# The first attention's values: weights stationary and transposed back, instead of doubled tokens stationary

## The diff under test

The values are projected like q and k: new jobs `vt` with the weights stationary and a half's 296 token columns moving, one for each half and each 128 features. ScalarE copies each result to `v1T`, every image's tokens written twice by one instruction (a broadcast read of PSUM). A value job then is four transposes of 74 stationary columns (two images, two feature chunks), into the same PSUM layout as before; its reader on ScalarE is as it was. The arrays of doubled tokens and `x1_pairs` are gone. The jobs are in another order, with value jobs between the two q/k pairs of a set, and in other banks; the value product and denominators of the first block wait for fewer of the reads.

```diff
--- before.py
+++ after.py
@@ -137,8 +137,7 @@
         wqlo = sbuf(proj, "wqlo", [P, 5, KC, D], F32R, "right")
         x1hi = sbuf(proj, "x1hi", [P, KC, TP], F32R, "right")
         x1lo = sbuf(proj, "x1lo", [P, KC, TP], F32R, "right")
-        x1hi2 = sbuf(proj, "x1hi2", [P, KC, B, 2, S], F32R, "right")
-        x1lo2 = sbuf(proj, "x1lo2", [P, KC, B, 2, S], F32R, "right")
+        v1T = sbuf(proj, "v1T", [P, KC, B, 2, S], F32, "right")
         wo = sbuf(first, "wo", [P, KC, D])
         biasb = sbuf(first, "biasb", [R, 2, D])
         tok = ExitStack()
@@ -237,7 +236,7 @@
         out_done = sem("out_done")
         names = """pool_setup ident_ready bias_ps bias_sb wabs tot_ps wscale clip_t tern_pre tern_ready sq_done msq_ready rrms_ready
             qpar dqs_ready amaxed yround_ready qb_ready qT_ps proj_ps h0_ready lnv_ready rstd_ready xhat_ready x1T_ps x1hi_ready
-            x1lo_ready x1_twice wqhi_ready wqlo_ready w2hi_ready w2lo_ready act_read rope_t proj1_ps qT2_sb
+            x1lo_ready wqhi_ready wqlo_ready w2hi_ready w2lo_ready act_read rope_t proj1_ps qT2_sb
             s_ps exp_ready en_ready en_late_ready pv_ps den_ps rden_ready yT_ready yT_pad op_ps h0b_ready h1_ready x2T_ps x2hi_ready
             x2lo_ready qk2_ps qk2_ready gate_ps ez_ready gchain onehot_ready gtop_ready gates_ready onehot_ps maskT_ready pads_ready
             s2_ps sc_ready sub_ready e2_ready schain sum_ready rs_ready p2_ready pt_ps pv2_ps ptb_ready vehi_ready velo_ready ve_ps
@@ -265,16 +264,23 @@
         def qk_set(hf, c):
             return [("qk", hf, c, kind) for kind in range(4)]
 
-        PJ = qk_set(0, 0) + qk_set(0, 1) + [("v", m, 0, 0) for m in range(NV // 2)] + qk_set(1, 0)
-        PJ += [("v", m, 0, 0) for m in range(NV // 2, NV)] + qk_set(1, 1)
-        NPJ, NEARLY = len(PJ), KC * 4
-        PJB = [6, 7, 0, 1] + [2, 3, 4, 5] + [6, 7, 0, 1] + [2, 3, 4, 5] + [6, 7, 0, 1] + [6, 7, 4, 5]
+        def v_turned(hf):
+            return [("vt", hf, c, 0) for c in range(KC)]
+
+        def v_jobs(*pairs):
+            return [("v", m, 0, 0) for m in pairs]
+
+        PJ = qk_set(0, 0) + qk_set(0, 1) + v_turned(0) + qk_set(1, 0)[:2] + v_jobs(0) + qk_set(1, 0)[2:] + v_jobs(1)
+        PJ += v_turned(1) + v_jobs(2, 3) + qk_set(1, 1)[:2] + v_jobs(4, 5, 6, 7) + qk_set(1, 1)[2:]
+        NPJ, NEARLY = len(PJ), KC * 4 + KC
+        PJB = [6, 7, 0, 1] + [2, 3, 4, 5] + [6, 7] + [0, 1] + [6] + [2, 3] + [7] + [4, 5] + [6, 7] + [4, 5]
+        PJB += [0, 1, 2, 3] + [6, 7]
         PJPREV = [max([m for m in range(n) if PJB[m] == PJB[n]], default=-1) for n in range(NPJ)]
         QSTEPS = 5
 
         def act_reads(n):
 
-            return len([j for j in PJ[:n + 1] if j[0] == "v" or j[3] % 2 == 0])
+            return len([j for j in PJ[:n + 1] if j[3] % 2 == 0])
 
         def rope_reads(n):
 
@@ -573,7 +579,11 @@
                 if what == "qk" and kind % 2:
                     return
                 act.wait_ge(sm["proj1_ps"], n + 1)
-                if what == "qk":
+                if what == "vt":
+                    ins = act.activation(v1T[:, c, a * B // 2:(a + 1) * B // 2],
+                                         bcast(ps[:, PJB[n], 0:HALF].rearrange("p (i s) -> p i s", s=S), 2, 2),
+                                         ACT.Copy)
+                elif what == "qk":
                     if n == 0:
 
                         act.wait_ge(sm["qb_ready"], G)
@@ -631,13 +641,6 @@
                 x1_hi(g)
                 w2_hi(g - 2)
 
-            def x1_pairs(hf):
-                tc, im = slice(hf * HALF, (hf + 1) * HALF), slice(hf * B // 2, (hf + 1) * B // 2)
-                for once, twice in ((x1hi, x1hi2), (x1lo, x1lo2)):
-                    src = once[:, :, tc].bitcast(F32).rearrange("p c (i s) -> p c i s", s=S)
-                    for p_ in range(2):
-                        act.activation(twice[:, :, im, p_], src, ACT.Copy).then_inc(sm["x1_twice"], 1)
-
             def exps(b, kind):
 
                 if kind == 0 and b >= 2:
@@ -656,10 +659,6 @@
 
             for n in range(NPJ):
                 proj_read(n)
-                if n == 2:
-                    x1_pairs(0)
-                elif n == 6:
-                    x1_pairs(1)
 
             def ve_hi(u):
                 act.wait_ge(ve_in[u % NVR], 16 * (u // NVR + 1))
@@ -1158,7 +1157,7 @@
 
             def bank_free(m):
 
-                if PJ[m][0] == "v" or PJ[m][3] % 2 == 0:
+                if PJ[m][3] % 2 == 0:
                     pe.wait_ge(sm["act_read"], act_reads(m))
                 if PJ[m][0] == "qk":
                     pe.wait_ge(sm["rope_t"], rope_reads(m))
@@ -1177,18 +1176,18 @@
                     pe.wait_ge(sm["h0_ready"], G)
                 else:
                     qT_there(G - 1)
-                if what == "qk":
+                if what != "v":
                     for k in range(KC):
-                        wb, tc, col = WB[kind], slice(a * HALF, (a + 1) * HALF), slice(c * P, (c + 1) * P)
+                        wb, tc, col = WB[kind] if what == "qk" else 4, slice(a * HALF, (a + 1) * HALF), slice(c * P, (c + 1) * P)
                         ins = split3(pe, ps[:, PJB[n], 0:HALF], wqhi[:, wb, k, col], wqlo[:, wb, k, col],
                                      x1hi[:, k, tc], x1lo[:, k, tc], k == 0, k == KC - 1)
                 else:
-                    pe.wait_ge(sm["x1_twice"], 4 * (2 * a * 2 // B + 1))
+                    pe.wait_ge(sm["act_read"], act_reads(PJ.index(("vt", 2 * a * 2 // B, KC - 1, 0))))
                     for ii in range(2):
                         for k in range(KC):
-                            xh, xl = (x[:, k, 2 * a + ii].rearrange("p a s -> p (a s)") for x in (x1hi2, x1lo2))
-                            ins = split3(pe, ps[0:2 * S, PJB[n], ii * D:(ii + 1) * D], xh, xl,
-                                         wqhi[:, 4, k], wqlo[:, 4, k], k == 0, k == KC - 1)
+                            i, o = 2 * a + ii, ii * D + k * P
+                            ins = pe.transpose(ps[0:2 * S, PJB[n], o:o + P],
+                                               v1T[:, k, i].rearrange("p a s -> p (a s)"), cst[:, 0:P])
                 ins.then_inc(sm["proj1_ps"], 1)
 
             for what, n in START:
@@ -1238,8 +1237,8 @@
 
             def attend(b):
                 if b < 2:
-                    pe.wait_ge(sm["act_read"], act_reads(NPJ - 1))
-                    pe.wait_ge(sm["rope_t"], rope_reads(NPJ - 1))
+                    pe.wait_ge(sm["act_read"], act_reads(NPJ - 1 if b else NPJ - 3))
+                    pe.wait_ge(sm["rope_t"], rope_reads(NPJ - 1 if b else PJ.index(("qk", 1, 1, 1))))
                 if b >= 2:
                     pe.wait_ge(sm["yT_ready"], b - 1)
                 for ii in range(BI):
```

## What the kernel has to compute

```python
h = tok(x, weight, class_token, pos_embedding)      # 16 images x 37 tokens, 256 wide
# first attention, 16 heads of 16, x = layernorm(h)
qkv = x @ Wqkv                                       # 256 -> 3 x 256
q, k, v = split(qkv, 3)                              # each to heads
num = exp(rotate(q) @ rotate(k).T * scale)
den = sum(exp(q @ k.T * scale))                      # not rotated
y = where(causal, num / den, 0) @ v
h = h + y @ Wout + bout
# second attention: 8 heads of 64, 8 experts for values and outputs, one chosen for each head and token
h = h + ffn(layernorm(h))
```

## Baseline

| | |
|---|---|
| median of 3 runs | 237.33 us (236.32 to 237.74) |
| profiled execution's own time | 235.97 us |
| its span | 233.9 us |
| PE busy | 208.5 us (89%), 2074 matmuls |
| DVE busy | 161.5 us (69%) |
| ACT busy | 97.3 us (42%) |
| POOL busy | 75.5 us (32%) |
| granted TensorE clock | full in all 40 slices |
| chain that ended last | PE 76%, DVE 14%, issue 4%, DMA 3% |

### Profiler output for the unedited kernel

The page is one execution under the profiler, slowest core; times in us unless marked ns, Lnnn a source line. Parts: engine busy times, 40 slices in busy tenths (PEclk is TensorE's granted clock), DMA queues, the critical chain, the costliest instruction groups (busy, mean ns, idle before and its releaser), DMA issues.

```text
span 233.9 us, 5028 instructions
## 1 busy us (share of the span) xinstructions
PE 208.5 (89%) x2074; PEld 196.1 (84%) x2074; DVE 161.5 (69%) x268; ACT 97.3 (42%) x177; POOL 75.5 (32%) x78
## 2 busy tenths in 40 slices
PE   0155969999996999999999999999999999999994
PEld 0034759999785679999999999999989999999994
DVE  1788897762886777712246726737998979998872
ACT  3687859956774135673411715326320031000000
POOL 1151799000575243141273865706900000000000
PEclk9999999999999999999999999999999999999999
DMA  6999000000000002014049960400220210000003
GB/s 196 264 317 387 12 3 1 0 3 0 3 6 3 3 1 91 3 69 137 5 150 235 223 246 0 182 0 1 92 90 3 90 59 35 0 0 3 0 0 104
DMA packets 5598, 17.64 MB, mean 75 GB/s; under 512 B 997, under 2 KB 1832, under 8 KB 5320
## 3 DMA queue, kind: packets, MB, share of 16 engines
q1 hardware_dynamic: 5576, 17.32, 23.9%
HBM read 16.66 MB, written 0.67 MB: 74 GB/s over the span
## 4 chain that ended last, share of the span: by engine, by line
PE 76%; DVE 14%; issue 4%; DMA 3%; ACT 1%; SPq 1%; POOL 0%; DVEq 0%
PE ps L257 20%; PE ps L259 19%; PE ps L258 19%; PE ps L1236 4%; PE ps L1395 4%; DMA tw<-tok_weight 3%; PE ps L1443 2%; DVE rden L935 2%; PE ps L1279 2%; DVE stat L812 2%; PE ps L1254 1%; PE ps L1266 1%; PE ps L1423 1%; PE ps L1293 1%; DVE vT L1035 1%
## 5 line engine op out<-in xcount | busy, mean ns | idle before, releaser
L1071 DVE TENSOR_TENSOR gx<-maskb,oT 128x1184 fp32r<-128x1184 uint8 x32 | 45.3, 1442 | 5.1 <-PE ps L259 5.1
L1035 DVE COPY_PREDICATED vT<-maskb,ps 128x592 f32<-128x592 uint8 x28 | 23.3, 832 | 26.1 <-PE ps L259 26.1
L257 PE MATMUL ps<-x2hi,velo 128*128 128x296 f32 x128 | 39.6, 309 | 0.4 <-DVE vT L1035 0.4
L257 PE MATMUL ps<-gx,oelo 128*128 128x296 f32 x128 | 38.5, 300 | 0.0
L259 PE MATMUL ps<-gx,oehi 128*128 128x296 f32 x128 | 38.3, 299 | 0.0
L259 PE MATMUL ps<-x2hi,vehi 128*128 128x296 f32 x128 | 38.2, 298 | 0.0
L258 PE MATMUL ps<-gx,oehi 128*128 128x296 f32 x128 | 38.1, 298 | 0.0
L258 PE MATMUL ps<-x2lo,vehi 128*128 128x296 f32 x128 | 38.0, 297 | 0.0
L257 PEld LDWEIGHTS ps<-x2hi,velo 128*128 128x128 f32 x128 | 24.1, 188 | 0.7 <-DVE vT L1035 0.6
L258 PEld LDWEIGHTS ps<-x2lo,vehi 128*128 128x128 f32 x128 | 24.2, 189 | 0.0
L258 PEld LDWEIGHTS ps<-gx,oehi 128*128 128x128 f32 x128 | 24.1, 189 | 0.0
(11 more groups left out here) (149 smaller groups left out, 490.8 us busy)
## 6 DMA issues: line engine op xcount, KB each, us to landing
veraw<-value_w SPq DMA_DIRECT2D x8, 512.0 KB, 4.4
oeraw<-output_w SPq DMA_DIRECT2D x8, 512.0 KB, 3.8
maskb<-mask_rows SPq DMA_DIRECT2D x8, 296.0 KB, 7.4
xp<-x_rows SPq DMA_DIRECT2D x6, 336.0 KB, 9.2
wqraw<-w_qkv SPq DMA_DIRECT2D x1, 1280.0 KB, 13.4
w2raw<-w_qkgate SPq DMA_DIRECT2D x1, 1088.0 KB, 15.6
tw<-tok_weight SPq DMA_DIRECT2D x1, 768.0 KB, 7.8
out<-yo SPq DMA_DIRECT2D x4, 148.0 KB, 1.9
```

The source lines that it names most:

```text
L257: pe.matmul(o, llo, rhi, start=start, stop=False)
L1035: dve.copy_predicated(by_half(vT[:, c, 0:T]), by_half(maskb[:, c * NE + e]), ps[:, VB[n % 2]:VB[n % 2] + 2, 0:HALF]).then_inc(sm["sel_read ...
L1071: dve.tensor_tensor(gx[:, k % NGR].rearrange("p a b t -> p a (b t)"), bcast(maskb[:, k], 1, 2), oT[:, c].bitcast(F32), ALU.mult).then_inc( ...
```

## Forecast, written ahead of the run

TensorE was taken to bound the q/k/v projections; its 4.6 us less, with ScalarE's lag of some 0.7 us, was written as 3.8 us net, so 237.3 - 3.8 = 233.5 us, range 232.3 to 236.2 us.

## Timing with the edit

The kernel now needs 2.4% less time.

The changed kernel takes 231.17 us (231.05 to 231.67) against 237.54 us: a ratio of 0.9755, 95% interval 0.9713 to 0.9798. The medians differ by 6.4 us, where 3.8 us were forecast; the interval stands for 4.8 to 6.8 us. The new time lies 1.1 us under the low end of the range. Ratios and intervals here are formed from the executions outside the chip's slower state and are not quotients of the medians given (231.17 / 237.54 would be 0.973). The profiled execution of the changed kernel took 231.26 us.

What follows compares the result with a forecast made beforehand.

Steps and rivals of the forecast that it cites:

- The main cause: q/k/v projections: TensorE sheds 96 value matmuls (11.4 us), gains 24 matmuls (3.3 us) and 32 transposes (3.5 us): 4.6 us less.
- a small wait for the last copy of x1: Before the first value matmul: it started just after the last x1 copy ended; that small gap closes too, no size given.
- The price of a transpose: Turning the values back on TensorE: 0.11 us for each transpose, from six holding the chain 0.66 us; 3.5 us for 32.
- the deduction for ScalarE: Last four value jobs, 0.83 us each on ScalarE against 0.44 us on TensorE: first exponential some 0.7 us after TensorE could feed it.
- the sum made of it: Whole projection stretch: TensorE's 4.6 us less, with ScalarE falling some 0.7 us behind, written as net 3.8 us earlier.
- the claim that behind the stretch everything only shifts: After the projections: only chained work, no transfer keeping its own time, so the 3.8 us shift should reach the end.
- The rival: Projections: TensorE waits about 1 us at some five hand-overs to ScalarE's queue; about 240 us; slower by over 1% had 0.06.

## Review

### Why the direction was right and the size too small

**The main cause, forecast and shown: TensorE has less to do where it was the limit.** The prediction put the 96 value matmuls that go (11.4 us) against 24 longer matmuls (3.3 us) and 32 transposes (3.5 us), 4.6 us less, and added, without a figure, that a small wait for the last copy of x1 would close. From the first copy of q on ScalarE (the mark in what follows) to the last projection matmul on TensorE it was 21.97 us before and 17.12 us after: 4.85 us less. That is the 4.6 us and that wait, which was about 0.25 us (39.90 to 40.29 us between two starts that are otherwise 0.14 us apart). The first exponential of the softmax came 4.54 us sooner after the mark. That the stretch goes by TensorE is shown by the opposite test: with the 24 new matmuls done twice, 3.3 us of TensorE and nothing else, the first exponential came 3.28 us later and the kernel took 234.70 us instead of 231.17 us.

**The price of a transpose was right.** It was read as the distance of starts, 0.11 us, and came out so (four in 0.44 us, eight in 0.87 us on the chain). The duration column says 0.27 us for each, and at that price in a row the 32 transposes would be 8.7 us, more than the 8.1 us that the other matmuls set free (11.4 - 3.3). The Trainium skill, "TensorE: Matmul & The Clock Gate", Part 4: PE-mode transpose, has about 275 ns for a 128x128 bf16 transpose inside a kernel; the trace's 272 ns of these fp32 transposes agrees as a duration. The Trainium skill, "Trainium Kernel Development and Optimization", Performance Expectations, calls matmul busy time a bad metric of how close a kernel is to its limit, because matmuls are pipelined. The trace agrees: the 32 durations add up to 8.7 us, while by their starts the transposes took 3.5 us.

**The steps that failed: the deduction for ScalarE with the sum made of it, and the claim that behind the stretch everything only shifts.** The gain came out 2.6 us over the 3.8 us forecast: 0.7 us of that up to the first exponential, 0.5 us behind it, and 1.3 us that lie outside the compared stretch of the two traces. For the first part, the prediction took off 0.7 us, because ScalarE reads the last four value jobs at 0.83 us each while TensorE makes one in 0.44 us. ScalarE does fall behind, but the step from the last projection matmul to the scores grew only from 0.22 to 0.54 us, so the lag cost 0.3 us. The sum also put the closing wait at nothing: 4.6 - 0.7 is 3.9 us, and with the 0.25 us 4.15 us, not the 3.8 us that was written. With the measured lag it is 4.85 - 0.3 = 4.5 us, as the first exponential showed. That part alone would have led to 237.3 - 4.5 = 232.8 us; what lies below comes from the next two.

**Behind the stretch: 0.5 us of idle TensorE went.** The prediction saw only chained work there, so that the shift would reach the end as it was. From the first exponential to the third reciprocal of the softmax it was 13.66 us before, 13.67 us in a repeat, 13.18 us after and 13.19 us in its repeat. The difference is an idle stretch between score matmuls that no event in the trace ends: it makes a group of 32 of them 1.70 us long instead of 1.22 us. The three traces of kernels with doubled tokens stationary (the kernel before twice, and once with the new order alone) have it, at different matmuls, and in the last of them the stretch was 13.95 us; no such gap is listed in the five traces of kernels with the values turned back, whose stretches were 13.18 to 13.35 us. It is not a transfer in flight: no DMA packet moved from 70 to 72 us around the gap at 71.13 us, nor from 67.4 to 69.9 us around that of the repeat at 68.40 us. Why it goes with the form is open.

**Not in the two traces: another 1.1 to 1.3 us.** From the mark to the end the two kernels differ by 5.06 us, in a repeat of each by 197.81 - 192.75 = 5.06 us again. The medians differ by 6.4 us, those over more executions by 237.37 (40 of the kernel before) - 231.17 (10 of the changed one) = 6.2 us; the interval of the ratio, 4.8 to 6.8 us, takes in 5.06 us as well, so part of the rest can be chance. Two pieces of it can be named, both without a cause. The time of an execution outside its span was 2.09 us in the median before and 1.79 us after, 0.3 us; over all kernels with doubled tokens it was above 1.95 us in 39 of 50 executions, with the values turned back in none of 22. And a mean granted clock of 0.99 to 0.998 came in 17 of 40 executions before and 3 of 10 after; without these the medians are 236.60 and 231.08 us, 0.8 us lower before and 0.1 us after. What a lower clock costs depends on where it falls. In one trace of the kernel before TensorE ran at 1.2 GHz for about 3 us ahead of the changed stretch, and the mark came 0.9 us later than in the first trace, while just ahead of the fall the two had stood level to 0.1 us (the same transposes start at 31.84 and 31.91 us). In one trace of the changed kernel (mean 0.998) the clock fell only in the last 1.2 us, when TensorE was done, and the execution was the shortest of the ten, 230.48 us. Whether the change made the costly fall rarer, or ten executions are too few to tell, is open. The range had been laid about the median of three, though the profiled execution at hand, 235.97 us, already lay 1.4 us under it: that spread should have widened it downward.

**The rival.** The forecast named waits of TensorE for ScalarE as the way to lose. They are real: with the eight copies of x1 put back on ScalarE, unread, TensorE waited 1.9 us for the copy of the turned values and the kernel took 233.21 us; with the new form but the value jobs straight behind the turned projections, it waited twice 0.8 us and took 233.28 us. The change avoids both, as the copies are gone and q/k matmuls stand between a copy and its reader. The new order without the new form gained nothing measurable (ratio 0.9994, 0.9957 to 1.0031). So the gain of 4.5 us is TensorE's shorter work, and the order and the lighter ScalarE each keep 2 us of it from being lost.

### What to carry to other kernels

Price TensorE's work by the distance of starts in its timeline, not by the duration column. A projection that keeps the weights stationary and turns the small result back can be cheaper than one that moves the weights once for every image, even with the transposes: here 96 matmuls became 24 and 32 transposes. When a product needs a copy out of PSUM first, put other matmuls between the copy and its reader, and check that the copying engine has room. Count stretches of two traces from a common mark inside them, and look at the spread of executions before laying a narrow range about a median.

### What was not expected of the hardware

TensorE's idle stretch without a releaser in the scores (about 0.5 us in both traces of the kernel before, a third in the kernel with the new order alone) and 0.3 us outside the span go with a change that is elsewhere; both repeat, and neither has a cause in the profile. The half clock for 3 us was seen in one traced execution of the kernel before and in that of the changed kernel with its turned projections doubled. It began each time behind a wait of TensorE of 0.83 us, but the first trace of the kernel before has such a wait of 0.83 us at the same place, and its clock was full throughout.
